# Attention rounds in another order: the second-pass unit goes first and its masks open the bank, two units' probabilities meet v in one block

## The chip, the cores and the metric

The kernel runs on one core of a Trainium2 chip. The metric is the device time of one execution in microseconds; the median over several runs is compared. A profiled execution of the same program gives the trace. Engine names are those of the profile: PE is the matrix engine (PEld its weight loads), DVE the vector engine, ACT the scalar engine, POOL GpSimd, SP the sync engine, which here only issues DMAs.

## The reference

A macaron block on x of shape (2, 512, 512): half a gated FFN, attention, half a gated FFN. The first and the last part are not touched by the change. The attention part, cut to what matters:

```python
qkv = clip(einsum('bsd,ed->bse', hidden, w_qkv), -8, 8)
q, k, v = split(qkv, 3, axis=-1)
q, k = layer_norm(q, ...), layer_norm(k, ...)          # over all 512 channels
scores = einsum('bqhd,bkhd->bhqk', q, k) * 16 ** -0.5  # 32 heads of 16 channels
scores = where(rel <= 0, scores + slope[h] * rel, -inf)
probs = softmax(scores, axis=-1)
attn = einsum('bhqk,bkhd->bqhd', probs, v)
x = x + einsum('bsd,ed->bse', attn, w_out)
```

## The kernel before

The 32 heads of the two batches are worked in 16 **groups** G of four heads (`GH`, `NG`). A group goes through two passes. The **first pass** computes query x key scores (`first_scores`, on PE), adds the causal mask on PE with small bf16 products (`mask_first`), and DVE takes each query's maximum (`take_max`, L957 and L954). `shift` (DVE) turns the maxima into two columns, `turn_shift` (PE, L1269) transposes them into PSUM bank TB, `take_shift` (ACT, L715) copies them to `m_t`, and `load_shift` (four small DMAs, L440) puts them as two more contraction rows into the operand ring. The **second pass** computes key x query scores with the maximum already subtracted (`second_scores`, L1227), masks them (`mask_second`), ACT takes the exponent into `probs` (`exp`, L707; four buffers), and PE multiplies with v (`probs_v`, L1287) into the one bank PV. `vext` has a column of ones, so a head's block is 17 wide, and each of the four heads of a group writes its own 32 partitions of PV (`tile_position=(0, 32*s)`). `take_output` (ACT, L723) copies PV out, `turn_output` (PE, L1300) transposes it into TB, and `normalise_output` (DVE) divides.

Each pass of a group is cut into five **units** (`UNITS_A`, `UNITS_B`) of 1024 score columns, in two PSUM banks. The units of a **step** s are done in five **rounds** i; step s has the first pass of group s and the second pass of group s - 2, so steps 0 and 1 have only first units and steps 16 and 17 only second ones. The same order of rounds is written out on every engine; each engine works strictly in that order.

PSUM has three **slots** of two banks for the units. `place_units` deals them out in turn, first unit, second unit, first unit and so on, so that each unit takes over the slot of the unit three places earlier. `slot_free` is the wait for that one: for a first unit that was a second unit (its `exp`), for a second unit a first one (its `take_max`). In the last two steps second units alternate between two slots.

From step 11 on the finished output of batch 0 is projected: `attn_turn` (PE, L1309) at the end of steps 11 to 14, `attn_high` (ACT) and `attn_low` (DVE), and in round 1 of steps 12 to 15 `project` (PE, L1324, L1325, L1331: 12 matmuls) into a slot of the same three ("Y"), which `attn_added` (DVE, L869) frees.

Before the attention, SP writes q and k of each 128-token tile t to DRAM (`write_staged`, L411, 1 MB per tile, 8 tiles) and reads them back per two groups as a **quad** (`load_quad`, L429: eight DMAs, 212 rows of 8 KB, 1.7 MB) into a ring of three. All of these, and the shifts, go through SP's one queue in the order of `attention_loads`. The v product of tile t (`v_product`, 12 matmuls) is done for tiles 0 to 2 before step 0, and for the others inside steps 0 and 1 (`V_AT`).

## Time and profile before

| | us |
|---|---|
| median of 3 runs | 792.21 (791.66 to 792.69) |
| the profiled execution, its own time | 792.61 |
| its span, first to last instruction | 790.7 |
| stretch of steps 0 and 1 (from the first scores) | 318.7 to 341.5 |
| step 2 | 341.5 to 361.9 |
| steps 3 to 11 | 361.9 to 457.9 |
| steps 12 to 15 | 457.9 to 522.3 |
| steps 16 and 17 | 522.3 to 541.5 |
| what follows (rest of the attention output, second FFN) | 541.5 to 790.7 |

The time of the profiled execution is 1.9 us more than its span; what is worked out on the span is read with that added. A step begins at its first score matmul on PE. In a view of stretches, PEclk is the mean granted clock of PE as a share of 2.4 GHz, so that 0.50 is 1.2 GHz, and DMA share is the mean busy share of the core's 16 DMA engines.

### The profile page before, as it was taken

Reading aid. Unit: us, or ns where it says so; the run is one execution under the profiler, and the core shown is the slowest. Engines: PE = TensorE matmul, PEld = TensorE weight load, DVE = VectorE, ACT = ScalarE, POOL = GpSimd, SP = SyncE. Lnnn points to the kernel's source line nnn. Section 1 sums busy time; section 2 is a strip of 40 time slices with the busy share of each in tenths; the row PEclk is TensorE's granted clock in tenths of the full one; section 3 lists DMA queues with packets and bytes.
Section 4 is the critical chain, followed back from the end, with each engine's and each line's share of the span. In section 5 each row is a group of like instructions: output and inputs, shape, how many; then the busy total and the mean of one; then the engine's idle time right before and its main releaser. Section 6 shows DMA issues by size and latency. Waiting matters only on the chain.

```text
span 790.7 us, 10792 instructions
## 1 busy us (share of the span) xinstructions
PE 743.4 (94%) x4346; PEld 558.1 (71%) x4346; DVE 312.9 (40%) x507; ACT 229.3 (29%) x364; POOL 264.3 (33%) x240
## 2 busy tenths in 40 slices
PE   3999999999999999859999988889999999999998
PEld 1788888888888888634444445546788888888886
DVE  6422121131155765546666655473631121131111
ACT  4421210112201366124555634375412210022200
POOL 4665630075455466000000200130365540075400
PEclk9999999999999999968999999999999999999999
DMA  7122200021222046660444440010022200021011
GB/s 269 51 81 80 94 27 0 1 80 55 92 77 84 1 140 158 199 189 10 90 91 92 90 113 20 2 42 1 27 80 80 93 27 1 0 80 55 14 53 54
DMA packets 19490, 55.24 MB, mean 70 GB/s; under 512 B 2736, under 2 KB 3248, under 8 KB 17712
## 3 DMA queue, kind: packets, MB, share of 16 engines
q1 hardware_dynamic: 19440, 54.54, 23.8%
q8 instruction: 35, 0.57, 0.3%
q14 instruction: 15, 0.12, 0.0%
HBM read 43.79 MB, written 11.80 MB: 70 GB/s over the span
## 4 chain that ended last, share of the span: by engine, by line
PE 89%; DVE 4%; issue 2%; DMA 2%; ACT 1%; POOL 1%; SPq 1%; ACTq 0%
PE ps L1050 22%; PE ps L1052 22%; PE ps L1051 22%; PE ps L1287 7%; PE ps L1227 4%; PE ps L1214 3%; DVE row_max L957 3%; PE ps L1240 3%; PE ps L1300 1%; PE ps L1324 1%; PE ps L1070 1%; PE ps L1325 1%; DMA x<-x_in 1%; PE ps L1331 1%; PE ps L1139 1%
## 5 line engine op out<-in xcount | busy, mean ns | idle before, releaser
L1050 PE MATMUL ps<-xt_hi,gu_hi 128*128 128x512 f32 x448 | 175.8, 392 | 0.4 <-issue 0.2
L1052 PE MATMUL ps<-xt_lo,gu_hi 128*128 128x512 f32 x448 | 175.3, 391 | 0.0
L1051 PE MATMUL ps<-xt_hi,gu_lo 128*128 128x512 f32 x448 | 174.6, 390 | 0.0
L558 POOL TENSOR_TENSOR act_lo<-act_f,act_hi 128x512 fp32r<-128x512 f32 x56 | 72.9, 1301 | 180.2 <-ACT act_hi L655 180.0
L880 DVE TENSOR_TENSOR act_f<-ps,silu_g 128x512 f32<-128x512 f32 x56 | 38.7, 691 | 222.7 <-PE ps L1052 134.7
L645 ACT ACTIVATE silu_g<-ps 128x512 f32<-128x512 f32 x56 | 33.5, 599 | 300.4 <-PE ps L1052 300.4
L707 ACT ACTIVATE probs<-ps 128x1024 f32<-128x1024 f32 x80 | 82.0, 1025 | 94.9 <-PE ps L1240 94.8
L542 POOL TENSOR_TENSOR gu_lo<-raw,gu_hi 128x1024 fp32r<-128x1024 f32 x28 | 69.4, 2479 | 111.2 <-ACT gu_hi L629 73.1
L957 DVE TENSOR_REDUCE row_max<-ps 128x2 f32<-128x768 f32 (+1 forms) x96 | 80.3, 866 | 57.8 <-PE ps L1240 57.8
L1050 PEld LDWEIGHTS ps<-xt_hi,gu_hi 128*128 128x128 f32 x448 | 84.1, 188 | 18.9 <-issue 1.7
L1051 PEld LDWEIGHTS ps<-xt_hi,gu_lo 128*128 128x128 f32 x448 | 84.1, 188 | 17.9
L1052 PEld LDWEIGHTS ps<-xt_lo,gu_hi 128*128 128x128 f32 x448 | 84.1, 188 | 18.0
L1051 PE MATMUL ps<-wd_hi,act_lo 128*128 128x512 f32 x224 | 88.1, 393 | 0.0
L1050 PE MATMUL ps<-wd_hi,act_hi 128*128 128x512 f32 x224 | 88.0, 393 | 0.0
L1052 PE MATMUL ps<-wd_lo,act_hi 128*128 128x512 f32 x224 | 87.3, 390 | 0.0
L869 DVE SCALAR_TENSOR_TENSOR x<-ps,x 128x512 f32<-128x512 f32 x40 | 27.6, 690 | 117.7 <-PE ps L1052 117.6
L1287 PE MATMUL ps<-probs,vext 128*17 128x384 f32 (+3 forms) x512 | 62.6, 464 | 0.1
L1227 PE MATMUL ps<-ring 54*128 54x512 f32 (+3 forms) x256 | 39.1, 364 | 18.7 <-DVE row_max L957 11.3
L1214 PE MATMUL ps<-ring 52*128 52x512 f32 (+3 forms) x256 | 41.2, 382 | 9.9 <-DVE x L869 7.3
L1214 PEld LDWEIGHTS ps<-ring 52*128 52x128 f32 x256 | 21.5, 195 | 39.3 <-issue 20.7
L1050 PEld LDWEIGHTS ps<-wd_hi,act_hi 128*128 128x128 f32 x224 | 42.0, 188 | 9.6
L1052 PEld LDWEIGHTS ps<-wd_lo,act_hi 128*128 128x128 f32 x224 | 42.1, 188 | 9.1
(104 smaller groups left out, 891.6 us busy)
## 6 DMA issues: line engine op xcount, KB each, us to landing
raw<-w_gu SPq DMA_DIRECT2D x28, 512.0 KB, 3.2
stacks<-staged SPq DMA_DIRECT2D x32, 256.0 KB
raw<-w_down SPq DMA_DIRECT2D x28, 256.0 KB, 2.6
ring<-stacks SPq DMA_DIRECT2D x16, 288.0 KB
ring<-stacks SPq DMA_DIRECT2D x16, 256.0 KB
raw<-w_qkv SPq DMA_DIRECT2D x6, 512.0 KB, 3.2
ring<-stacks SPq DMA_DIRECT2D x16, 176.0 KB
x<-x_in SPq DMA_DIRECT2D x8, 256.0 KB, 7.4
```

What stands on the lines that cost most here:

```text
L542: nc.gpsimd.tensor_tensor(lo, v, hi.bitcast(F32), ALU.subtract).then_inc(piece_lo, 1)
L558: nc.gpsimd.tensor_tensor(act_los[f][:, slot_of(c), at], act_fs[f][:, n % 2, :], act_his[f][:, slot_of(c), at].bitcast(F32), ALU.subtract) ...
L645: nc.scalar.activation(silu_gs[f][:, n % 2, :], ps[:, 2 * (n % 2), :], ACT.Silu).then_inc(silu_done, 1)
L707: nc.scalar.activation(probs[:, idx % PROBS, 0:2 * w].rearrange("p (e n) -> p e n", e=2), ps[:, bank:bank + 2, 0:w], ACT.Exp).then_inc(exp ...
L880: nc.vector.tensor_tensor(act_fs[f][:, n % 2, :], ps[:, 2 * (n % 2) + 1, :], silu_gs[f][:, n % 2, :], ALU.mult).then_inc(act_f_ready, 1)
L957: last = nc.vector.tensor_reduce(row_max[:, G % 2, :, j, qt], ps[:, bank:bank + 2, col:col + w], mybir.AxisListType.X, ALU.max)
L1050: nc.tensor.matmul(dst, w[0], v[0], start=first, stop=False)
L1051: nc.tensor.matmul(dst, w[1], v[0], start=False, stop=False)
L1052: return nc.tensor.matmul(dst, w[0], v[1], start=False, stop=last)
L1214: nc.tensor.matmul(ps[:, bank + e, col:col + w].rearrange("p (t n) -> p t n", n=P), ring[p][rows, 0, qt, block_of(G, j), :], ring[p][rows, ...
L1227: nc.tensor.matmul(ps[:, bank + e, col:col + w].rearrange("p (t n) -> p t n", n=P), ring[p][rows, 1, kc, block_of(G, j), :], ring[p][rows, ...
L1287: last = nc.tensor.matmul(ps[32 * s:32 * s + VW, PV, kc * P:S], vext[:, b, kc, head_of(G, e, j), :], probs[:, (NU * G + i) % PROBS, e * wi ...
```

## The change

Seven edits, in the words of the code:

1. On PE, a round is now: second unit (`mask_second`, then `second_scores`), then first unit (`first_scores`, `mask_first`). Slots are dealt out in that order too. It was: both scores, then both masks, the first unit ahead of the second.
2. The masks of a second unit carry the `start` flag and the scores add to them; the signal `b_filled` sits on the last score matmul. The number of matmuls is the same.
3. `probs_v` is called for units (0, 1) at the end of round 2, for (2, 3) at the end of round 4, and for (4) in round 0 of the next step; within a call the matmuls are sorted by key block. It was (0, 1) in round 3, (2) in round 4, (3) and (4) in rounds 0 and 1 of the next step.
4. `turn_output` opens round 3; `take_output` is in round 0 (it was round 2); in step 1 `turn_shift` and `take_shift` of group 0 are in round 1 (it was round 3).
5. `attn_added` follows `take_max` of round 1 (it followed that of round 2).
6. The v product of tile 3 is done before step 0, those of 4 to 7 inside the steps; banks 6 and 7 change places.
7. SP's order: both first quads come right after the writes of tiles 0 to 3, then the writes of tiles 4 and 5, the shift of group 0, the writes of 6 and 7, the shift of group 1, and only then quad 2. It was: quad 0 after tile 3, quad 1 after tile 5, all writes before the first shift, quad 2 right after the shift of group 0. From step 4 on the order is as it was.

```diff
-PV_AT = {3: (0, 1), 4: (2,)}
-PV_LATE = {0: 3, 1: 4}
+PV_AT = {2: (0, 1), 4: (2, 3)}
...
-V_AT = {(0, 0): 3, (0, 2): 4, (0, 4): 5, (1, 0): 6, (1, 2): 7}
+V_FIRST = 4
+V_AT = {(0, 0): 4, (0, 2): 5, (0, 4): 6, (1, 1): 7}
...
         for i in range(NU):
+            if s >= 2:
+                place(("B", s - 2, i), taken % 3 if s < NG else 1 + taken % 2)
+                taken += 1
             if s < NG:
                 place(("A", s, i), taken % 3)
-                taken += 1
-            if s >= 2:
-                place(("B", s - 2, i), taken % 3 if s < NG else 1 + taken % 2)
                 taken += 1
...
-                for t in range(TILES):
+                for t in range(QT):
                     write_staged(t)
-                    if t in (3, 5):
-                        load_quad(t // 2 - 1)
+                load_quad(0)
+                load_quad(1)
+                write_staged(QT)
+                write_staged(QT + 1)
                 for s in range(1, NG + 1):
                     load_shift(s - 1)
                     if s == 1:
+                        write_staged(QT + 2)
+                        write_staged(QT + 3)
+                    if s == 2:
                         load_quad(2)
                     if s >= 4 and s % 2 == 0 and s // 2 + 1 < QUADS:
                         load_quad(s // 2 + 1)
...
-                    if i == (3 if s == 1 else 1) and 0 <= s - 1 < NG:
+                    if i == 1 and 1 <= s <= NG:
                         take_shift(s - 1)
-                    if i == 2 and s >= 3:
+                    if i == 0 and s >= 3:
                         take_output(s - 3)
...
-                    if i == 2 and 0 <= s - 1 - FIRST_OUT < QT:
+                    if i == 1 and 0 <= s - 1 - FIRST_OUT < QT:
                         attn_added(0, s - 1 - FIRST_OUT)
...
             def second_scores(G, i):
                 p, bank = phys_of(quad_of(G)), 2 * slot_of_unit["B", G, i]
-                if i == 0:
-                    pe.wait_ge(shift_loaded[G % 2], 64 * (G // 2 + 1))
-                slot_free(("B", G, i))
...
-                                         start=col == 0, stop=False, skip_group_check=True)
+                                                start=False, stop=True, skip_group_check=True)
+                last.then_inc(b_filled, 1)
...
             def mask_second(G, i):
 
+                if i == 0:
+                    pe.wait_ge(shift_loaded[G % 2], 64 * (G // 2 + 1))
+                slot_free(("B", G, i))
...
-                for i in units:
-                    parts = segments(UNITS_B[i], False)
-                    width = sum(w for _, _, _, w in parts)
-                    for kc, j, col, w in parts:
+                parts = [(i, part) for i in units for part in segments(UNITS_B[i], False)]
+                for i, (kc, j, col, w) in sorted(parts, key=lambda p: p[1][0]):
...
             for s in STEPS:
                 for i in range(NU):
+                    if i == 3 and s >= 3:
+                        turn_output(s - 3)
+                    if s >= 2:
+                        mask_second(s - 2, i)
+                        second_scores(s - 2, i)
                     if s < NG:
                         first_scores(s, i)
-                    if s >= 2:
-                        second_scores(s - 2, i)
-                    if s < NG:
                         mask_first(s, i)
-                    if s >= 2:
-                        mask_second(s - 2, i)
+                    if i == 1 and 1 <= s <= NG:
+                        turn_shift(s - 1)
                     if (s, i) in V_AT:
                         v_product(V_AT[s, i])
...
+                    if i == 0 and s >= 3:
+                        probs_v(s - 3, (NU - 1,))
                     if i == 1 and 0 <= s - 1 - FIRST_OUT < QT:
                         project(0, s - 1 - FIRST_OUT)
-                    if i in PV_LATE and s >= 3:
-                        probs_v(s - 3, (PV_LATE[i],))
-                    if i == 3 and s >= 3:
-                        turn_output(s - 3)
                     if i in PV_AT and s >= 2:
                         probs_v(s - 2, PV_AT[i])
```

## Rows read from the trace of the kernel before

**Rows 1.** The page: the span, and one line of the DMA issues.

```profile
span 790.7 us, 10792 instructions
...
stacks<-staged SPq DMA_DIRECT2D x32, 256.0 KB
```

**Rows 2.** Stretches: length, busy of the engines, PEclk, DMA share, GB/s.

```profile
318.70:341.50 22.80, 22.52 (x137) 15.97 (x137) 14.62 (x21) 1.04 (x2) 0.98 (x1) 0.93 0.63 202
341.50:361.90 20.40, 11.68 (x90) 6.27 (x89) 7.59 (x11) 5.61 (x7) 0.00 (x0) 0.58 0.57 142
361.90:457.90 96.00, 87.16 (x987) 47.46 (x985) 65.19 (x102) 53.82 (x66) 4.74 (x2) 1.00 0.42 83
457.90:522.30 64.40, 55.96 (x499) 31.76 (x498) 33.31 (x51) 26.15 (x33) 2.37 (x1) 0.92 0.14 29
522.30:541.50 19.20, 17.28 (x180) 8.46 (x178) 12.30 (x23) 16.57 (x23) 7.10 (x9) 1.00 0.13 43
541.50:790.70 249.20, 245.83 (x1092) 201.34 (x1092) 60.98 (x95) 41.17 (x71) 88.84 (x62) 1.00 0.13 45
```

**Rows 3.** Timeline of PE, 399 to 408 us, rounds 3 to 1: start, us.

```profile
399.99 0.50 PE L1227 MATMUL ps<-ring 54*128 54x384 f32 x4 [0.99 <-DVE row_max L957]
...
401.35 1.05 PE L1287 MATMUL ps<-probs,vext 128*17 128x512 f32 x8
...
403.36 1.04 PE L1287 MATMUL ps<-probs,vext 128*17 128x384 f32 x8
404.33 0.49 PE L1214 MATMUL ps<-ring 52*128 52x512 f32 x2
...
405.30 1.04 PE L1287 MATMUL ps<-probs,vext 128*17 128x384 f32 x8
...
407.22 0.33 PE L1269 MATMUL ps<-ident_r,mcols 128*128 128x128 f32 x1
407.48 0.63 PE L1287 MATMUL ps<-probs,vext 128*17 128x256 f32 x8
```

**Rows 4.** Groups by line and shape, 340 to 545 us: busy, mean ns.

```profile
L707 ACT ACTIVATE probs<-ps 128x1024 f32<-128x1024 f32 x80 | 82.0, 1025 | 94.9 <-PE ps L1240 94.8
L957 DVE TENSOR_REDUCE row_max<-ps 128x2 f32<-128x1024 f32 x28 | 34.3, 1225 | 20.1 <-PE ps L1240 20.1
...
L1287 PEld LDWEIGHTS ps<-probs,vext 128*17 128x17 f32 x512 | 14.6, 97 | 23.0 <-issue 20.6 <-ACT probs L707 0.4
```

**Rows 5.** Timeline of SP's queue, steps 4 and 6: start, us.

```profile
376.70 2.56 SPq L440 DMA_DIRECT2D ring<-m_t  x4
...
397.91 2.56 SPq L440 DMA_DIRECT2D ring<-m_t  x4
```

**Rows 6.** Stretches around quads 2, 3 and 4, columns as in rows 2.

```profile
359.20:376.70 17.50, 16.52 (x182) 8.67 (x178) 11.22 (x16) 8.98 (x11) 0.00 (x0) 0.97 0.01 2
380.30:393.30 13.00, 12.02 (x137) 6.25 (x131) 8.89 (x16) 6.60 (x9) 0.00 (x0) 1.00 0.72 136
...
401.50:413.70 12.20, 11.22 (x129) 5.93 (x123) 8.29 (x15) 6.16 (x8) 0.00 (x0) 1.00 0.77 145
413.80:421.80 8.00, 7.02 (x89) 3.86 (x83) 5.32 (x7) 4.73 (x6) 0.00 (x0) 1.00 0.02 4
```

**Rows 7.** The chain that ended last, 339 to 350 us: start, us.

```profile
342.80 6.56 DMA ring<-m_t
```

**Rows 8.** Timeline of PE, before step 0 and in step 12.

```profile
318.71 0.49 PE L1214 MATMUL ps<-ring 52*128 52x512 f32 x2 [2.58 <-issue]
...
461.33 0.45 PE L1324 MATMUL ps<-wo_hi,at_hi 128*128 128x512 f32 x1
...
464.28 0.62 PE L1287 MATMUL ps<-probs,vext 128*17 128x256 f32 x8
...
467.79 0.50 PE L1214 MATMUL ps<-ring 52*128 52x384 f32 x4 [1.82 <-DVE x L869]
...
469.48 1.91 PE L1287 MATMUL ps<-probs,vext 128*17 128x512 f32 x8
```

More of the change, by code:

```diff
@@ L371, in v_bank @@
         def v_bank(t):
-            return (4, 5, 0)[t] if t < 3 else 6 + t % 2
+            return (4, 5, 0)[t] if t < 3 else 6 + (t + 1) % 2
         def piece_source(p):
@@ L944, in _ @@
             z_normalise(2 * TILES - 1)
-            for t in range(3):
+            for t in range(V_FIRST):
                 take_v(t)
@@ L1163, in v_product @@
                 elif t < 5:
-                    pe.wait_ge(z_taken, 2 * TILES - 1 + t % 2)
+                    pe.wait_ge(z_taken, 12 + t)
                 else:
@@ L1179, in _ @@
                     turn_z(n - 3)
-            for t in range(3):
+            for t in range(V_FIRST):
                 v_product(t)
-                turn_z(2 * TILES - 3 + t)
+                if t < 3:
+                    turn_z(2 * TILES - 3 + t)
             def free(unit):
@@ L1226, in second_scores, with causal @@
                         rows = slice(ROWS * e, ROWS * e + SHIFTED)
-                        nc.tensor.matmul(ps[:, bank + e, col:col + w].rearrange("p (t n) -> p t n", n=P),
-                                         ring[p][rows, 1, kc, block_of(G, j), :],
-                                         ring[p][rows, 0, kc:QT, block_of(G, j), :],
-                                         start=col == 0, stop=False, skip_group_check=True)
-            def causal(bank, first, count, every, half, at, width):
+                        last = nc.tensor.matmul(ps[:, bank + e, col:col + w].rearrange("p (t n) -> p t n", n=P),
+                                                ring[p][rows, 1, kc, block_of(G, j), :],
+                                                ring[p][rows, 0, kc:QT, block_of(G, j), :],
+                                                start=False, stop=True, skip_group_check=True)
+                last.then_inc(b_filled, 1)
+            def causal(bank, first, count, every, half, at, width, opens):
                 for h in range(2):
@@ L1242, in causal @@
                                                 part.unsqueeze(1).broadcast_to([ROWS, count, width[h]]),
-                                                start=False, stop=h == 1, skip_group_check=True)
+                                                start=opens and h == 0, stop=not opens and h == 1,
+                                                skip_group_check=True)
                 return last
@@ L1257, in mask_second @@
                 causal(2 * slot_of_unit["B", G, i], diagonals[0], len(parts), max(diagonals[-1] - diagonals[0], P),
-                       before_half, (0, 0), (ROWS, P)).then_inc(b_filled, 1)
+                       before_half, (0, 0), (ROWS, P), True)
             def turn_shift(G):
@@ L1263, in turn_shift @@
                 if G == 0:
-                    pe.wait_ge(v_clipped, TILES)
+                    pe.wait_ge(v_clipped, TILES - 1)
                 if G >= 3:
@@ L1280, in probs_v @@
                 pe.wait_ge(exp_done, NU * G + units[-1] + 1)
-                for i in units:
-                    parts = segments(UNITS_B[i], False)
-                    width = sum(w for _, _, _, w in parts)
-                    for kc, j, col, w in parts:
-                        for e in range(2):
-                            s = 2 * j + e
-                            last = nc.tensor.matmul(ps[32 * s:32 * s + VW, PV, kc * P:S], vext[:, b, kc, head_of(G, e, j), :],
-                                                    probs[:, (NU * G + i) % PROBS, e * width + col:e * width + col + w],
-                                                    start=kc == 0, stop=i == NU - 1, skip_group_check=True,
-                                                    tile_position=(0, 32 * s))
+                parts = [(i, part) for i in units for part in segments(UNITS_B[i], False)]
+                for i, (kc, j, col, w) in sorted(parts, key=lambda p: p[1][0]):
+                    width = sum(part[3] for part in segments(UNITS_B[i], False))
+                    for e in range(2):
+                        s = 2 * j + e
+                        last = nc.tensor.matmul(ps[32 * s:32 * s + VW, PV, kc * P:S], vext[:, b, kc, head_of(G, e, j), :],
+                                                probs[:, (NU * G + i) % PROBS, e * width + col:e * width + col + w],
+                                                start=kc == 0, stop=i == NU - 1, skip_group_check=True,
+                                                tile_position=(0, 32 * s))
                 last.then_inc(pv_step, len(units))
@@ L1349, in _ @@
                     if (s, i) == (1, 4):
-                        pe.wait_ge(v_clipped, TILES - 1)
+                        pe.wait_ge(v_clipped, TILES)
                         keep_warm(WARM, PV).then_inc(warmed, 1)
-                    if i == (3 if s == 1 else 1) and 0 <= s - 1 < NG:
-                        turn_shift(s - 1)
+                    if i == 0 and s >= 3:
+                        probs_v(s - 3, (NU - 1,))
                     if i == 1 and 0 <= s - 1 - FIRST_OUT < QT:
                         project(0, s - 1 - FIRST_OUT)
-                    if i in PV_LATE and s >= 3:
-                        probs_v(s - 3, (PV_LATE[i],))
-                    if i == 3 and s >= 3:
-                        turn_output(s - 3)
                     if i in PV_AT and s >= 2:
@@ L1367, in _ @@
                         turn(2, TURNS_AT[s, i])
-            for i in PV_LATE:
-                probs_v(NG - 1, (PV_LATE[i],))
+            probs_v(NG - 1, (NU - 1,))
             def last_attention(j):
```

2 lines of the change are left out of this document (1 added, 1 removed).

## Prediction

> **What bounds the kernel now.** The diff touches the attention alone, so I first cut the trace into stretches [rows 2]. Read the length of each, then PE's busy time, PEclk and the DMA share. Steps 3 to 11 take 96.0 us, 10.67 a step; steps 12 to 15 take 64.4, or 16.1 a step; step 2 takes 20.4 at a mean clock of 0.58; the 249.2 us behind are not touched. So 223 us of a 790.7 us span [rows 1, 2] can move.
>
> Next the timeline of one step [rows 3]. A round without extras is 0.97 us (404.33 to 405.30: two units' scores and masks). The v block of unit 2, with two of the four column groups at work, takes 403.36 to 404.33, also 0.97; the block of units 0 and 1, with four, has the same length (1.05 with its tail) for twice the streams. And at 399.99 a second unit has stood 0.99 us for `take_max`: its slot belonged to the first unit just before it, and one maximum over 1024 columns takes 1.23 us [rows 4]. With a smaller such wait of 0.15 to 0.3 in round 2 these stalls are about 1.3 us a step. PE's own work is thus 10.6 - 1.3 = 9.3 us.
>
> Third, the DMA queue. In step 6 the shift goes out at 397.91 and quad 4 behind it; the 16 engines are 0.77 busy to 413.7 and then quiet [rows 5, 6], 15.8 us from the shift. Quad 3 needed 16.6 (376.70 to 393.3). Quad and next shift are both wanted two steps on, at the start of the step: step 6 begins at 404.33 - 10.6 = 393.7, only 0.4 us after quad 3. So before, PE and the queue are nearly level: this is what the reader should keep, as a step that gets cheaper on PE runs into the queue.
>
> Fourth, the start. The chain [rows 7] has the shift of group 0 landing 6.56 us after its last issue, at 349.4, behind the writes of tiles 6 and 7. Last, steps 12 to 15: PE stands 1.82 us for `attn_added` (467.79), and the v block that follows takes 1.91 instead of 1.05 us [rows 8, 3], at the lower clock.
>
> **Part by part.**
>
> *Order of units and slots (edits 1, 2).* A second unit now waits for the maximum of two rounds earlier, a first one for the exponent of the unit just before it. From one second unit's last score to the next first unit lie a first unit and a second one, about 1.0 us; the exponent takes 1.03 [rows 4] and some 0.1 of signals. So 1.3 us of stalls go and 0.15 comes back in each of two rounds: -1.0. The masks are as many as before; as openers I price them at 0, bounds 0 and 0.1 a round. DVE's work stays inside: 65.2 of 96.0 us [rows 2] are 7.2 a step.
>
> *Blocks of v (edit 3).* Unit 3's block moves into unit 2's: four column groups at work, -0.97 a step, 16 times. Bounds: 0.97, as the (0, 1) block shows, and 0, if 16 streams queue up.
>
> One rule of the Trainium skill speaks against this: "TensorE: Matmul & The Clock Gate", Part 3, "What overlaps and what doesn't", says a weight load overlaps running matmuls only when its row group differs, and all four blocks here use all rows. By it, eight more loads of 97 ns would leave 0.2 of the 0.97. The row is against it: the (0, 1) block has eight loads of 97 ns and ends in about 1.0 us [rows 3, 4].
>
> *A step on PE alone* is then 10.6 - 1.3 + 0.3 - 0.97 = 8.65, say 8.7 us.
>
> *The queue, steps 4 to 11.* Nothing in edit 7 changes it here. From a step's start to its shift is 4.2 us before (393.7 to 397.91). Round 0 now holds unit 4's block (0.63 with its tail, rows 3; 0.56 without) instead of unit 3's (0.97), and the exponent no longer waits for a first unit's part: 3.65. From the shift to the end of the quad 16.2, the mean of the two; 0.3 for the next shift's last packets. Two steps cannot be shorter than 3.65 + 16.2 + 0.3 = 20.15, though PE needs 17.4. So PE stands some 2.7 us once every two steps. After 2.58 and 1.82 us of idling [rows 8] the clock fell in this trace (0.93 and 0.92 in rows 2, and 1.91 for 1.05), and the fall would lie on the 3.65 us. There a block goes from 1.05 to 1.91; some 3 us at 1.2 GHz cost 1.2, and not every time: 1.0. Two steps: 21.15, against 21.2 before. The gain of edits 1 to 3 is eaten here.
>
> *The start (edits 4, 6, 7).* Tile 3's product fills the 2.58 us before 318.71 and runs at full clock; step 0 stays at 318.9, with one product fewer behind it. `turn_shift` of group 0 comes two rounds and two products earlier, some 8.5 us, so its last issue is near 334 instead of 342.8 [rows 7]. It then waits for the queue, in which 2.1 MB (8 x 256 KB, rows 1) now stand behind it: at 202 GB/s [rows 2] 10.4 us. It lands at 349.4 - 10.4 = 339.0. PE is through step 1 at about 337 (318.9 + 22.8, less a product of 2.95 and the slow start). The wait now stands ahead of step 2's first unit too, which used to go before it: PE has nothing for 2 us, and ACT and DVE wait with it, instead of the 8.7 us of the 20.4 without matmuls in rows 2. The eight writes behind the shift take SP some 5 us to issue (0.6 each, rows 5), to 340, and the shift of group 1 is due at 341: nothing late. Quad 1 is wanted at step 2 only and comes earlier. But quad 2 has the same bytes ahead of it: it was through at 359.2 [rows 6] and cannot be earlier, and the shift of group 2 is behind it. Step 4 starts at 360.0. It was 361.9 + 10.6 = 372.5.
>
> *Steps 4 to 11* are four pairs: 360.0 + 4 x 21.15 = 444.6 for step 12, which was 457.9. Quad 7 is issued in step 12 and steps 12 and 13 are long enough for it (20.15 against 24.2).
>
> *Steps 12 to 15 (edit 5 too).* `project` is 461.33 to 464.28, 2.95 us [rows 8]; `attn_turn` 0.6, an estimate from the four transposes of about that size. The second unit of round 3 takes Y's slot; `attn_added` (0.7) now runs while PE does round 2 and the (0, 1) block: hidden, and 1.3 if that cover were gone. A step is 8.35 + 2.95 + 0.6 + 0.2 = 12.1, the last one 11.5: 47.8 against 64.4. The low clock goes with the stall.
>
> *Steps 16 and 17.* ACT is busy 16.6 of 19.2 us [rows 2] and keeps its work; slots still alternate. 18.7, bounds 17.5 and 19.2.
>
> *Sum.* 444.6 + 47.8 + 18.7 = 511.1; it was 541.5. With 249.2 the span is 760.3, with 1.9 outside it 762. The profiled execution is 0.4 above the median, so against 792.2 the same 762 stands.
>
> **The rivals.**
>
> A, *the queue does not bind*. Shifts overtake quads or quads go faster once PE is out of the way; then eight steps take 8.7: 360.0 + 69.6 = 429.6, 15 us less, 747. For it: nothing in before tests it. Against: the 6.56 us of rows 7. The Trainium skill ("DMA: Bandwidth & Descriptors", "Queues, rings and completion order") has each DMA engine take descriptors in ring order, which also speaks against it; the row agrees.
>
> B, *the low clock stays on* for two stretches each time, as in step 2, where 1.2 GHz lasted well past the idling (0.58 over 20.4 us). The shift is 0.6 to 1.0 later per pair: +3 to +4, 766.
>
> C, *the v blocks do not merge* (the rule above): hidden in steps 4 to 11, 0.78 in each of six later steps: +4.7, 767.
>
> D, *the first shift comes no earlier*, because SP is held up issuing the writes behind two quads. Step 2 then starts at 349.4, quad 2 goes out in it some 4 us on, +16.2: step 4 at 370, 772.
>
> E, *slower: the clock stays at 1.2 GHz*. A block at 1.91 for 1.05 means that each us at that level gives 0.45 back. 30 us of gain are gone after some 65 us more of it, of the 172 between 339 and 511. With all of them a step of 8.7 takes 15.8 and one of 12.1 takes 22.0: 339 + 10 x 15.8 + 88 + 22 + 249 + 2 = 858; with the 65, no change. Against: steps 3 to 11 ran at 1.00 with a stall of 0.99 in each [rows 2, 3].
>
> **The numbers.** What a measurement can tell from no change is about 0.2%, 1.6 us. Forecast (757 to 765) 0.48; A 0.09; B 0.17; C 0.08; D 0.08; E 0.04; mixtures 0.06. A range from 753 to 773 leaves out most of A and E. Faster: all but E and an unforeseen wait of its size, 0.94; same 0.02; slower 0.04.
>
> **What would show it.** Right: L1227's waits end with DMA ring<-m_t every second step, about 2.5 us each, and L957 is gone from them; two steps of 3 to 11 take 20 to 21.5 us; step 4 starts at 359 to 362; PEclk is under 1.00 in steps 3 to 11 and 1.00 in 12 to 15; L1287 in x16 blocks of about 1.05; a step of 12 to 15 takes 12. Wrong: steps of 8.7 throughout (A), v blocks near 1.8 (C), the first L1227 at 349 (D), `probs` as the releaser of more than 0.5 us a step, or new waits for `attn_added`.

## The result

The changed kernel takes 762.41 us (median of 4 runs, 761.64 to 763.41) against 791.97 (791.66 to 792.69) beside it: a ratio of 0.9626, 95% interval 0.9610 to 0.9643. The profiled execution has a span of 759.9 us. The forecast was 762 by code time and 760.3 by span. The total is right, but two of its terms were off by 4 us each in opposite directions, so it is read here stage by stage.

First the stretches, cut where the steps begin, with the columns of [rows 2]: from 318.70, where step 0 began before, to its new start at 320.87, steps 0 and 1, step 2, step 3, steps 4 to 11, steps 12 to 15, steps 16 and 17, and the untouched rest.

```profile
318.70:320.87 2.17, 0.47 (x3) 0.07 (x2) 0.69 (x1) 0.00 (x0) 1.26 (x1) 1.00 0.71 136
320.87:340.20 19.33, 17.76 (x127) 12.61 (x128) 14.05 (x20) 1.55 (x2) 0.00 (x0) 1.00 0.60 184
340.20:352.16 11.96, 7.33 (x102) 4.12 (x103) 7.85 (x13) 5.17 (x6) 0.00 (x0) 0.92 0.66 206
352.16:364.09 11.93, 11.68 (x115) 6.09 (x113) 5.99 (x9) 5.87 (x7) 0.00 (x0) 0.65 0.55 103
364.09:444.61 80.52, 71.32 (x881) 39.20 (x882) 60.32 (x92) 46.92 (x59) 4.72 (x2) 0.94 0.50 98
444.61:492.67 48.06, 46.00 (x500) 28.28 (x502) 32.15 (x50) 25.32 (x33) 2.38 (x1) 1.00 0.20 41
492.67:510.70 18.03, 14.46 (x171) 7.44 (x171) 12.60 (x23) 15.39 (x23) 7.34 (x9) 1.00 0.13 47
510.70:759.90 249.20, 245.75 (x1092) 201.26 (x1092) 59.42 (x95) 41.13 (x71) 88.83 (x62) 1.00 0.13 45
```

The last row has the length of its counterpart in [rows 2] to the hundredth, so all of the 30.8 us lies ahead of it. Step 4 begins at 364.1 instead of 372.5 (8.4 us), steps 4 to 11 take 80.5 instead of 85.4 (4.9), steps 12 to 15 take 48.1 instead of 64.3 (16.3), steps 16 and 17 18.0 instead of 19.2 (1.2).

More than half of the gain is thus in steps 12 to 15. In the kernel before, PE's waits from 341 to 541 us have this line:

```profile
PE ps L1214 <- DVE x L869: 7.3, 4, 1.8
```

Four times, once in each of these steps, PE stood for `attn_added`. In the changed kernel no such wait is left there. PE's idle time in the four steps went from 8.4 us (64.40 less 55.96 busy, [rows 2]) to 2.1 (48.06 less 46.00), and its busy time fell by 10.0 us. The low clock is part of that: a mean of 0.92 over 64.4 us is some 10 us at 1.2 GHz, which is an estimated 5 us lost, and the four steps now run at 1.00.

Now one step on PE, to be held against [rows 3] (start, us, line; L1230 is the second unit's scores, L1220 the first's, L1244 the masks, L1294 v):

```profile
403.61 0.26 PE L1244 MATMUL ps<-before_half,ident_half 64*128 64x64 bf16 x4 [0.29 <-DMA ring<-m_t]
403.68 0.51 PE L1230 MATMUL ps<-ring 54*128 54x512 f32 x2
404.02 0.41 PE L1220 MATMUL ps<-ring 52*128 52x512 f32 x2
404.26 0.26 PE L1244 MATMUL ps<-after_half,ident_half 64*128 64x128 bf16 x4
404.45 0.63 PE L1294 MATMUL ps<-probs,vext 128*17 128x256 f32 x8
...
407.33 1.05 PE L1294 MATMUL ps<-probs,vext 128*17 128x512 f32 x8
...
410.60 0.50 PE L1220 MATMUL ps<-ring 52*128 52x256 f32 x4 [0.24 <-ACT probs L712]
...
411.21 1.06 PE L1294 MATMUL ps<-probs,vext 128*17 128x384 f32 x16
412.20 0.26 PE L1244 MATMUL ps<-before_half,ident_half 64*128 64x64 bf16 x4
```

The step is 8.6 us. Three things are to be seen. A round is 0.84 us (403.61 to 404.45), where it was 0.97. The 0.99 us behind `take_max` has gone, and 0.24 behind an exponent came. And the sixteen v matmuls of two units take 1.06 us, as long as the eight of one unit took (1.04, [rows 3]).

Then the waits of PE, 338 to 515 us: engine and line, what it waited for, us in total, times, longest.

```profile
PE ps L1244 <- DMA ring<-m_t: 10.8, 6, 3.8
PE ps L1220 <- ACT probs L712: 4.5, 16, 0.7
PE ps L1277 <- DVE mcols L976: 2.1, 2, 1.4
PE ps L1294 <- ACT probs L712: 1.6, 2, 0.9
PE ps L1244 <- DVE row_max L962: 1.1, 2, 0.8
```

The stall behind the maximum is all but gone (it was 5.9 us in six steps). The wait for the shift, `ring<-m_t`, is now the largest, as forecast: 5.6 of its 10.8 us lie from step 4 to the start of step 12, the other 5.2 at the starts of steps 2 and 3. The queue of [rows 5, 6] is the new bound. One place of it, with the issue of a shift (first fence, SP's timeline) and the end of the wait two steps on (second fence, PE's), which is for the next shift, behind the quad:

```profile
367.19 2.56 SPq L440 DMA_DIRECT2D ring<-m_t  x4
```

```profile
383.39 0.26 PE L1244 MATMUL ps<-before_half,ident_half 64*128 64x64 bf16 x4 [2.20 <-DMA ring<-m_t]
```

Step 4 begins at 364.09; 3.10 us later the shift of its round 1 goes out with the quad behind it, and 16.20 us after that PE may go on. It had stood 2.20 us, and the granted clock was 1.2 GHz from 384.36 for 6.83 us. A wait of 2.31 us for the same queue two pairs of steps later, ended at 423.13, was not followed by a low clock: the length of one wait does not settle it.

### The profile page after: what moved, and what is told of

It is laid out like the page before. It is cut to its first block, busy times and chain, and to the rows that moved or that the text cites. A ratio compares the mean times of both kernels' runs of the same rounds, so it can differ in the third digit from the quotient of the medians.

```text
span 759.9 us, 10792 instructions
## 1 busy us (share of the span) xinstructions
PE 720.2 (95%) x4346; PEld 548.1 (72%) x4346; DVE 311.9 (41%) x507; ACT 226.3 (30%) x364; POOL 264.8 (35%) x240
## 4 chain that ended last, share of the span: by engine, by line
PE 83%; DMA 5%; DVE 3%; ACT 3%; SPq 3%; issue 2%; POOL 1%; ACTq 0%; DVEq 0%
PE ps L1055 23%; PE ps L1057 23%; PE ps L1056 23%; DMA ring<-m_t 4%; PE ps L1294 3%; PE ps L1244 2%; PE ps L1220 2%; ACT probs L712 2%; SPq L440 2%; PE ps L1230 1%; PE ps L1331 1%; SPq L411 1%; DMA x<-x_in 1%; PE ps L1332 1%; PE ps L1338 1%
## 5 line engine op out<-in xcount | busy, mean ns | idle before, releaser
L712 ACT ACTIVATE probs<-ps 128x1024 f32<-128x1024 f32 x80 | 80.3, 1024 | 68.0 <-PE ps L1230 68.0
L1056 PEld LDWEIGHTS ps<-wd_hi,act_lo 128*128 128x128 f32 x224 | 42.1, 188 | 8.9
L1294 PE MATMUL ps<-probs,vext 128*17 128x256 f32 (+3 forms) x512 | 46.8, 463 | 1.6 <-ACT probs L712 1.6
L1220 PE MATMUL ps<-ring 52*128 52x512 f32 (+3 forms) x256 | 37.6, 353 | 6.3 <-ACT probs L712 4.5
L547 POOL TENSOR_TENSOR wo_lo<-raw,wo_hi 128x1024 fp32r<-128x1024 f32 x2 | 4.7, 2360 | 109.7 <-ACT wo_hi L634 109.7
```

The costliest lines, as they stand in the source:

```text
L547: nc.gpsimd.tensor_tensor(lo, v, hi.bitcast(F32), ALU.subtract).then_inc(piece_lo, 1)
L712: nc.scalar.activation(probs[:, idx % PROBS, 0:2 * w].rearrange("p (e n) -> p e n", e=2), ps[:, bank:bank + 2, 0:w], ACT.Exp).then_inc(exp ...
L1056: nc.tensor.matmul(dst, w[1], v[0], start=False, stop=False)
L1220: nc.tensor.matmul(ps[:, bank + e, col:col + w].rearrange("p (t n) -> p t n", n=P), ring[p][rows, 0, qt, block_of(G, j), :], ring[p][rows, ...
L1294: last = nc.tensor.matmul(ps[32 * s:32 * s + VW, PV, kc * P:S], vext[:, b, kc, head_of(G, e, j), :], probs[:, (NU * G + i) % PROBS, e * wi ...
```

## The experiments

Twelve kernels, all timed beside the kernel before on the same chip; every ratio is to it. The changed kernel was not timed beside them, so two changed kernels are told apart by their ratios' intervals (the changed kernel's is 0.9610 to 0.9643), and where these overlap only the steps of the traces are compared. Four of them ("thin") leave part of the work out, to free the queue: of quads 3 to 7 only the first quarter of each row is moved, so that later groups compute on partly stale q and k. All instructions and their sizes on PE, ACT and DVE stay.

### Is the queue the bound of steps 4 to 11?

`thin_quads`, on the changed kernel, and `before_thin_quads`, the same edit on the kernel before:

```diff
+                        whole = ring[p][rows, a].rearrange("p t k n -> p (t k n)").bitcast(F32)
+                        size = 512 if Q >= RINGS else KC * S
-                        sp.dma_start(ring[p][rows, a].rearrange("p t k n -> p (t k n)").bitcast(F32),
-                                     stacks[b, a, 2 * i + e, row:row + n].bitcast(F32)).then_inc(quad_loaded[p], 16)
+                        sp.dma_start(whole[:, 0:size],
+                                     stacks[b, a, 2 * i + e, row:row + n, 0:size].bitcast(F32)).then_inc(quad_loaded[p], 16)
```

> The changed kernel, but of quads 3 to 7 only a quarter of each row is moved (the rest of the ring keeps older values, so the scores of groups 6 to 15 are not the reference's); the count of DMAs is the same. If the queue binds steps 4 to 11 of the changed kernel (80.5 us from 364.1 to 444.6), they now run at PE's own pace, 8.6 to 8.7 us each, some 69.5: 11 us less, 751. If PE or ACT binds them and the quads only happen to end near, 762 as before, 760 at the least.

> The kernel before with the same thinned quads 3 to 7 (the same part left out). If PE's stall for the maximum bound it and not the queue, steps 3 to 11 stay at 10.6 us and the time at 792 within 0.5. If the queue was already binding, it gains several us.

Measured: 754.41 us (753.68 to 760.26), ratio 0.9540, 95% 0.9502 to 0.9577, which is 8.0 us below the changed kernel; and 791.91, ratio 0.9994 (0.9984 to 1.0005), no difference. Five steps of `thin_quads`, columns as above:

```profile
371.38:414.18 42.80, 41.54 (x551) 23.17 (x551) 34.62 (x56) 28.34 (x36) 0.00 (x0) 1.00 0.10 29
414.18:425.66 11.48, 9.74 (x113) 5.20 (x115) 8.49 (x12) 6.59 (x9) 2.37 (x1) 0.85 0.15 41
```

A step is 8.56 us, five times in a row, and no wait for `ring<-m_t` is left from step 4 on. Steps 4 to 11 take 73.3 us instead of 80.5, and step 4 begins 1.3 us earlier (362.8). Rival A's condition, that nothing holds PE but its own work, holds here and gives the gain; in the changed kernel it does not hold, so rival A is refuted. In the kernel before, the same thinning gave nothing: its steps stayed at 10.6 us. The queue became the bound by the change and was not one before. The 8.0 us fell short of the 11 expected because step 10 took 11.48 and step 11 10.51. That is another thing, in the second row, and it is found in DVE and POOL (timeline of `thin_quads`, 414 to 417 us):

```profile
414.38 2.37 POOL L549 TENSOR_TENSOR wo_lo<-raw,wo_hi 128x1024 fp32r<-128x1024 f32 x1 [94.83 <-ACT wo_hi L636]
415.03 1.76 DVE L977 CAST mcols<-row_max 128x16 fp32r<-128x16 f32 x1
417.05 0.19 PEld L1279 LDWEIGHTS ps<-ident_r,mcols 128*128 128x128 f32 x1 [0.83 <-DVE mcols L978]
```

A cast of 16 columns, 0.17 us elsewhere, takes 1.76 us here and ends 0.04 us after the POOL operation that began before it. PE waits behind it, and the granted clock is 1.2 GHz from 418.17 for 3.41 us. It comes again in step 11 (426.53, 1.75 us). The changed kernel has the same pair at 421.68 (1.72 us), where PE stands for the queue anyway, and at 432.63 (1.75 us) in step 11, which took 12.86 us with PE at 1.2 GHz from 435.56 for 3.41; a third, at 493.53, is in step 16. The kernel before has none. The Trainium skill ("SBUF — State Buffer", "Who interferes with whom") says that VectorE and GpSimd share one pair of ports as an exclusive lock, which a cast in a two-port mode takes, and that the later one blocks till the other is through; these rows agree (the cast ends with the POOL operation), though no row names the mode that this cast takes. `best`, below, moves the POOL operation away from the cast, and step 10 is short.

### A way round the queue that leaves nothing out

`quads_in_halves` does all the work. Each of quads 3 to 7 goes out as two halves of four DMAs, the first ahead of the shift of its even step, the second behind it:

```diff
-            def load_quad(Q):
+            def load_quad(Q, halves=(0, 1)):
...
-                for e in range(2):
+                for e in halves:
...
+                    split = s >= 4 and s % 2 == 0 and s // 2 + 1 < QUADS
+                    if split:
+                        load_quad(s // 2 + 1, (0,))
                     load_shift(s - 1)
...
-                    if s >= 4 and s % 2 == 0 and s // 2 + 1 < QUADS:
-                        load_quad(s // 2 + 1)
+                    if split:
+                        load_quad(s // 2 + 1, (1,))
```

> The changed kernel; in steps 4, 6, 8, 10 and 12 SP issues the first four DMAs of the quad ahead of the step's shift and the other four behind it. All work is done. If what binds steps 4 to 11 is that the quad starts only after the shift (3.1 us into the step, plus 2.6 of issue) and the next shift stands behind all of it, then half a quad (6.6 us) is through before the step ends at 8.6, and the other half before the next one ends: steps at PE's pace, 8 to 11 us less, 752 to 754. If the engines' share of one half delays the shift of the same step past 8.6 us, each step gets a wait of its own: 760 or slower.

Measured: 757.15 us (754.57 to 759.53), ratio 0.9558, 0.9539 to 0.9577: 5 us faster than the changed kernel, with intervals that do not meet. Steps 5 to 9, at full volume:

```profile
372.29:415.07 42.78, 41.53 (x550) 23.15 (x551) 34.61 (x56) 28.35 (x36) 0.00 (x0) 1.00 0.52 102
```

This is the PE-only step again, 8.56 us, with 3.5 times the bytes of `thin_quads` (102 against 29 GB/s, DMA share 0.52 against 0.10). So the quads' bytes by themselves cost PE nothing; their place in the queue did. A quad could only go out behind a shift that comes 3.1 us into the step, while its ring buffer is free late in the step before, and the next shift then stood behind all of it. The edit changes both, half of the quad goes out earlier and only half stands ahead of the next shift; which of the two counts more was not run apart. SP's timeline shows the first half going out at 378.96 and the second at 386.70, 7.7 us apart:

```profile
378.96 1.54 SPq L429 DMA_DIRECT2D ring<-stacks  x4
...
386.70 1.54 SPq L429 DMA_DIRECT2D ring<-stacks  x4
```

### The order of the two units

`first_ahead` puts the first unit ahead of the second again, on PE and in the dealing of slots, and leaves the rest. `first_ahead_thin` is the same with thinned quads, so that PE alone sets the step.

```diff
-                    if s >= 2:
-                        mask_second(s - 2, i)
-                        second_scores(s - 2, i)
                     if s < NG:
                         first_scores(s, i)
                         mask_first(s, i)
+                    if s >= 2:
+                        mask_second(s - 2, i)
+                        second_scores(s - 2, i)
```

> The changed kernel with the first unit ahead of the second again, in each round and in the dealing of slots; masks still open the second units, v blocks, start and projection as changed. If the order is worth 1.3 us a step on PE but steps 4 to 11 are bound by the queue, two steps need 2 x 9.9 = 19.8 us of PE against 20.1 of the queue: nearly nothing there, and some 1.3 to 2 in each of steps 2, 3 and 12 to 15: plus 7 to 10, 771. If the order matters everywhere: plus 16 or more, 778.

> The run before it, with the thinned quads too (same part left out). With the queue out of the way the order shows its whole price: steps 4 to 11 at 9.9 instead of 8.6 us, 10 us above the thinned changed kernel there and 7 to 10 in the other steps: 768 to 771 where that one has 751. If the order is worth nothing, both thinned kernels are alike.

Measured: 764.42 us (763.08 to 764.84), ratio 0.9647 (0.9632 to 0.9662); and 757.08 (755.02 to 758.48), ratio 0.9555 (0.9531 to 0.9580). Both missed their expectations of 771 and 768 to 771; neither interval is clear of the kernel that it is to be held against (0.9610 to 0.9643 for the first, 0.9502 to 0.9577 for the second), so the price of the order is read from the steps. Waits of PE in `first_ahead_thin` from 362 us on, and one of them on its timeline:

```profile
PE ps L1246 <- DVE row_max L964: 8.5, 16, 0.6
```

```profile
407.82 0.34 PE L1246 MATMUL ps<-before_half,ident_half 64*128 64x128 bf16 x4 [0.53 <-DVE row_max L964]
```

The wait for the maximum does come back, but as 0.53 us, not as the 0.99 of [rows 3], and a step is 9.03 us instead of 8.56. The order is worth 0.47 us a step, about half of what the forecast gave it. What shortened the stall even in the old order must then be among the other edits. The likely one is that a first unit's masks now follow its own scores directly, so that `take_max` starts earlier; this was argued and not run by itself. With the queue in place the order is worth nothing in steps 4 to 11 (80.6 against 80.5 us); it shows in steps 12 to 15 (52.0 against 48.1), but step 4 begins 2.3 us earlier, at 361.8. Without the queue it gives nothing over steps 4 to 11 either (72.9 us in `first_ahead_thin`, 73.3 in `thin_quads`): in the old order the cast and the POOL operation never meet (no cast over 0.3 us from 400 us on), and its steps 10 and 11 take 9.0 and 9.6 us instead of 11.5 and 10.5. What the new order saves in the other six steps, that meeting takes back.

### The masks as openers

`masks_close_thin` has the second unit's scores open the bank and its masks close it, as before, with thinned quads:

```diff
-                                                start=False, stop=True, skip_group_check=True)
-                last.then_inc(b_filled, 1)
+                                                start=col == 0, stop=False, skip_group_check=True)
...
-                        mask_second(s - 2, i)
                         second_scores(s - 2, i)
+                        mask_second(s - 2, i)
```

> The changed kernel with thinned quads 3 to 7 (that part left out) and the masks of the second units behind their scores again, with the signal on the masks; the second unit still goes first. Beside the thinned changed kernel, 754.4 with steps of 8.56: if the place of the masks makes a round 0.84 instead of 0.97 us and lets the exponent start earlier, steps are 9.2 to 9.4 and steps 12 to 15 12.8: plus 8 to 9, 763. If the masks' place is worth nothing, as the prediction priced it: 754 and steps of 8.56.

Measured: 759.34 us (757.2 to 761.5), ratio 0.9585 (0.9566 to 0.9604). Five steps take 43.93 us against the 42.80 of `thin_quads`: 8.79 a step, +0.23, less than expected. Round 1 of a step, scores first, from the v block's end to the transpose of the shift (L1278):

```profile
402.60 0.50 PE L1235 MATMUL ps<-ring 54*128 54x512 f32 x2
402.94 0.26 PE L1248 MATMUL ps<-before_half,ident_half 64*128 64x64 bf16 x4
403.01 0.48 PE L1222 MATMUL ps<-ring 52*128 52x512 f32 x2
403.33 0.26 PE L1248 MATMUL ps<-after_half,ident_half 64*128 64x128 bf16 x4
403.53 0.33 PE L1278 MATMUL ps<-ident_r,mcols 128*128 128x128 f32 x1
```

It is 0.93 us long, against 0.84 for the same round of `thin_quads` (398.35 to 399.19), with the masks first: with masks ahead, the scores start 0.07 us after them. Edit 2 was priced at 0 with bounds of 0 and a loss of 0.1 a round; it is a gain, 0.09 in such a round and 0.23 in a step. The medians are 4.9 us apart, but the intervals overlap (0.9502 to 0.9577 for `thin_quads`). In the traces 3.1 us of it lie before step 4 (step 3 took 13.1 us, with 1.2 GHz from 352.73 on), which was not resolved, and steps 4 to 11 as a whole are alike (73.5 against 73.3), since step 10 is 1.4 us shorter.

### The blocks of v

`v_apart` keeps the place of the v product of units 2 and 3 but calls it as two blocks in a row. `v_two_rounds` does unit 2 at the end of round 3 and unit 3 at the end of round 4, two column groups at work in each:

```diff
-                        probs_v(s - 2, PV_AT[i])
+                        for units in ((0, 1),) if i == 2 else ((2,), (3,)):
+                            probs_v(s - 2, units)
```

```diff
-PV_AT = {2: (0, 1), 4: (2, 3)}
+PV_AT = {2: (0, 1), 3: (2,), 4: (3,)}
```

> The changed kernel with the v products of units 2 and 3 one behind the other, as two blocks. If a block costs 0.97 us and is covered by the queue in steps 4 to 11: plus 0.97 in each of steps 12 to 15 and less in 16 and 17, where ACT is busy, 4 to 5.5 in all, 767. If the queue hides nothing: 16 x 0.97 = 15 more, 778. If joining the blocks saved nothing: 762.4.

> The changed kernel with the v product of unit 2 at the end of round 3 and that of unit 3 at the end of round 4, a round of scores between them. If what joins the blocks is that they stand next to each other on PE, each costs 0.97 us again: plus 0.97 in steps 12 to 15 (12.1 to 13.1) and in steps 2 and 3, a step of 8.56 becomes 9.5 but two of them still fit under the queue's 20.1 in steps 4 to 11: plus 5 to 6, 768. If the place doesn't matter to PE at all: 762.4, with steps 12 to 15 at 12.1.

Measured: 764.07 us (762.38 to 765.09), ratio 0.9644 (0.9631 to 0.9656); and 762.6 (759.74 to 767.89, 6 runs), ratio 0.9632 (0.9603 to 0.9661). The expectation of 767 for `v_apart` missed; of its branches, the one by which joining the blocks saves nothing (762.4) is the nearest, and its interval overlaps with the changed kernel's. So does that of `v_two_rounds`, which missed its 768; its total is that of the branch by which the place does not matter, but its steps are not. The block of `v_apart`, and the three of a step of `v_two_rounds` with the queue's wait behind them:

```profile
412.36 1.07 PE L1294 MATMUL ps<-probs,vext 128*17 128x384 f32 x16
413.36 0.26 PE L1244 MATMUL ps<-before_half,ident_half 64*128 64x64 bf16 x4
```

```profile
416.47 1.04 PE L1294 MATMUL ps<-probs,vext 128*17 128x384 f32 x8
...
418.37 1.05 PE L1294 MATMUL ps<-probs,vext 128*17 128x384 f32 x8
420.63 0.26 PE L1244 MATMUL ps<-before_half,ident_half 64*128 64x64 bf16 x4 [1.21 <-DMA ring<-m_t]
```

Two blocks called one behind the other take 1.07 us together; the four column groups' first matmuls begin at 412.36, .37, .38 and .39. For units 2 and 3 the sorting by key block is worth nothing that shows, adjacency is what counts: a block issued later runs beside the one before it if it uses other column groups. This is the strongest evidence against rival C. The rule quoted with it in the prediction, "TensorE: Matmul & The Clock Gate", Part 3, of the Trainium skill, is not what this trace shows for column groups: the loads of the second group begin at 412.36, while the first one's matmul (412.36, 0.50 us) runs, and all use the same 128 rows.

Apart by a round, the second block does cost PE time, 0.55 us a step (9.11 in even steps, 12.66 instead of 12.11 in steps 13 to 15), not 0.97: it covers the wait for the exponent in round 4 (from 364 us on, PE's waits for `probs` at L1220 fall from 3.7 us to 0.7). And in total it costs nothing. Steps 12 to 15 lose 2.2 us, but steps 4 to 11 gain 2.3 (78.2 us). PE's idle time at the queue is at most 1.2 us there and the clock stayed at 2.4 GHz through all of them, which is worth 1.0 us in the pair of steps 6 and 7; and the cast does not meet the POOL operation there, which shows in the pair of steps 10 and 11 (19.9 us instead of 21.4). The forecast took 0.97 off each of 16 steps on PE for this edit and gave it back to the queue in steps 4 to 11; bringing unit 3's block into unit 2's gave in time nothing that these runs can tell from zero, which is to some 2 us.

### `attn_added` a round later

```diff
-                    if i == 1 and 0 <= s - 1 - FIRST_OUT < QT:
+                    if i == 2 and 0 <= s - 1 - FIRST_OUT < QT:
```

> The changed kernel with attn_added behind the maximum of round 2 again. If freeing Y's slot early is needed: the second unit of round 3 waits some 0.5 us in each of steps 12 to 15, plus 2, 764.5; with a fall of the clock as before, 1.5 more a step, up to 770. If the work between (round 2, a v block, the transposes) covers it either way: 762.4 and no wait for L874.

Measured: 765.43 us (762.44 to 768.29), ratio 0.9664 (0.9644 to 0.9684). Steps 12 to 15 take 12.59 us each, +0.48, with this on PE in each of them:

```profile
467.64 0.34 PE L1244 MATMUL ps<-before_half,ident_half 64*128 64x128 bf16 x4 [0.42 <-DVE x L874]
```

The expectation of 764.5 was met within 1 us. So edit 5 is worth 0.5 us a step, not the 1.3 that the forecast put on losing the cover. Of the 1.8 us that PE stood in the kernel before, the rest is covered by what edits 3 and 4 put between round 2 and round 3: the v block of units 0 and 1 (465.59) and the four transposes of `turn_output` (466.57 to 467.2). The clock stayed at 2.4 GHz in these steps; in the kernel before it fell behind the wait of 1.8 us. No run brings that wait back whole, so the 16.3 us of steps 12 to 15 are not taken apart further.

### The order of the loads

`old_loads` gives the changed kernel SP's old order; `new_loads_alone` gives the kernel before the new one. The edit is edit 7 backwards and forwards.

```diff
-                for t in range(QT):
+                for t in range(TILES):
                     write_staged(t)
-                load_quad(0)
-                load_quad(1)
-                write_staged(QT)
-                write_staged(QT + 1)
+                    if t in (3, 5):
+                        load_quad(t // 2 - 1)
...
-                        write_staged(QT + 2)
-                        write_staged(QT + 3)
-                    if s == 2:
                         load_quad(2)
```

> The changed kernel with SP's order of before (all eight writes ahead of the first shift, quad 1 after tile 5, quad 2 after the first shift). If the queue's order made the start: the first shift lands near 349 again instead of 340, step 4 starts near 369 instead of 364, plus 5, 767. If all of the 8.4 us by which step 4 came earlier is this order: 771. If it came from PE's side (turn_shift and the v products): 762.

> The kernel before with SP's new order alone. The first shift is issued at 340.7 as before, but two writes fewer are ahead of it: it lands near 344.5 instead of 349.4. Quad 2 then ends near 367, and step 4 starts there instead of at 372.5: 5 us less, 787. If the first shift isn't the limit or quad 2 comes too late for step 4: 792 or more.

Measured: 766.28 us (765.12 to 770.06), ratio 0.9682 (0.9662 to 0.9702), as expected (767), with step 4 at 368.4; and 791.53 (787.64 to 793.89, 12 runs), ratio 0.9993 (0.9982 to 1.0004), where 787 was expected. PE in `old_loads`:

```profile
349.25 0.34 PE L1239 MATMUL ps<-before_half,ident_half 64*128 64x64 bf16 x4 [12.46 <-DMA ring<-m_t]
```

With the old order the first shift is back at 349.3, and PE stands 12.46 us for it. The loss in total is 4 us and not 9, since by then all other loads are in: steps 2 and 3 take 19.1 us there instead of 23.9. In the kernel before, the new order brought step 4 from 372.5 to 367.4 in the profiled execution, which was the fastest of the twelve (787.64). The median shows none of it: in the kernel before, this edit alone gives nothing that can be told from zero. Where the other eleven lost it was not seen, since only one was profiled; this stays open.

### The two repairs together, and a third

`best` is `quads_in_halves` with two more edits: `split_high` moves from the end of its step to round 2, so that POOL's `wo_lo` does not meet the cast; and tile 7 is written behind the shift of group 4, so that the shift of group 1 need not wait for it.

```diff
                     load_shift(s - 1)
                     if s == 1:
                         write_staged(QT + 2)
-                        write_staged(QT + 3)
...
+                    if s == 5:
+                        write_staged(QT + 3)
...
+                    if i == 2 and s in WO_AT:
+                        for n in range(QT):
+                            act.wait_ge(written[n], WRITES * B)
+                        split_high(WO_PIECES[WO_AT[s]])
...
```

> Quads in halves around the shift, as before, and two things that the runs pointed to. The split of the next weights on ACT moves from a step's end to behind the exponent of round 2, so that POOL's 2.38 us part doesn't meet DVE's small cast (1.75 us beside it, 0.17 otherwise): if the two hold each other up, step 10 goes from 11.5 to 8.6 us. And the write of tile 7 goes behind the shift of group 4, so that the shift of group 1 lands near 349 instead of 352 and the low clock in step 2 is shorter: 2 us. In all 5 below the halved quads: 752. If the cast was slow for another reason and the queue gives nothing: 757.

Measured: 759.88 us (758.8 to 761.36), ratio 0.9592 (0.9580 to 0.9605): 2.7 us slower than `quads_in_halves`, where 752 was expected. Both edits did what they were for: step 10 is 8.57 us, not 11.49, and step 4 begins at 362.2, not 363.7. But the late write of tile 7 cost more than it gave, on SP (first fence) and PE (second):

```profile
379.24 3.32 SPq L411 DMA_DIRECT2D stacks<-staged  x4
388.41 0.75 SPq L429 DMA_DIRECT2D ring<-stacks  x2
```

```profile
397.94 0.34 PE L1248 MATMUL ps<-before_half,ident_half 64*128 64x64 bf16 x4 [7.32 <-DMA ring<-m_t]
```

Quad 4 is the first of batch 1 and `load_quad` waits for all four tiles of its batch. The writes of tile 7 landed at 388.34, and the quad's first half went out 0.07 us later, instead of at 378.96. PE stood 7.32 us for the shift behind it, and the clock was at 1.2 GHz from 393.85 for 13.65 us. Halves with `split_high` moved and tile 7 left alone was not run. It is the version these runs point to; the best one measured is `quads_in_halves`.

## Why the prediction was right, and where it was not

**The PE-only step: right in total.** 8.65 to 8.7 was forecast, 8.56 measured (in `thin_quads`). Inside it the parts were mis-sized: the order 0.47 instead of 1.0, the merged v 0.55 instead of 0.97, the masks +0.23 gained instead of 0. Their sum, 1.25, is 0.8 short of the fall from 10.6 to 8.56. Effects taken out one at a time need not add up, and the masks' place behind the first unit's own scores was in none of these runs. That the sum of such parts came out within 0.1 us is in part luck.

**The queue as the new bound: right, shown.** "PE stands some 2.7 us once every two steps" was 2.20, 0.29, 2.31 and 0.82. "Two steps" were forecast at 21.15 us and took 19.4, 20.2, 19.5 and 21.4. Two terms were off. From a step's start to its shift is 3.10 us, not 3.65, as a round became 0.84 us long. The clock was charged 1.0 per pair; behind the queue's wait it fell in one pair of the first three (PEclk 0.83 there and 1.00 beside it):

```profile
364.09:383.45 19.36, 16.67 (x222) 9.24 (x224) 14.94 (x25) 11.00 (x14) 0.00 (x0) 1.00 0.48 93
383.45:403.68 20.23, 19.43 (x224) 10.46 (x224) 13.27 (x20) 11.37 (x14) 0.00 (x0) 0.83 0.46 89
403.68:423.20 19.52, 16.67 (x224) 9.26 (x224) 15.93 (x24) 11.90 (x15) 2.17 (x1) 1.00 0.48 93
```

The fall costs PE 2.8 us of busy time in its pair, but the pair is only 0.8 longer, since most of that time PE would have stood for the queue anyway. The term from shift to wanted data (16.2 + 0.3) measured 16.2 and 16.3. The fourth pair is as long as forecast for a reason that the forecast did not have, the cast of step 11 and the low clock behind it. The four pairs together took 4.1 us less than forecast.

**"Nothing late" at the shift of group 1: wrong.** Step 0 began at 320.9 and not at 318.9: with tile 3's product ahead of it, it came 2.2 us later than before. The last issue of the first shift was then at 336.2 (forecast: near 334), but it landed at 340.1 for 339.0, so D is refuted. But the eight writes behind it were said to take SP "some 5 us to issue", to 340. SP's timeline and the chain:

```profile
336.85 8.21 SPq L411 DMA_DIRECT2D stacks<-staged  x8
345.10 3.07 SPq L440 DMA_DIRECT2D ring<-m_t  x4
```

```profile
338.17 0.56 SPq L411
338.78 1.24 SPq L411
...
347.56 4.45 DMA ring<-m_t
```

They took 8.21, the last five 1.2 us each, and the shift of group 1 went out at 345.10 and landed at 352.0. PE stood 3.78 us for it, the clock was at 1.2 GHz from 350.22 for 10.24 us, and step 3 took 11.93 us. Step 4 began at 364.1 instead of 360.0: +4.1, and outside the 359 to 362 that the forecast gave as a sign of being right. Quad 2, from which the forecast worked out its 360.0, did not set it: it had landed at 362.2 and the shift behind it at 363.0, and PE has no wait for the queue at the start of step 4. `best`, where tile 7 is not in the way, began it at 362.2.

**Steps 12 to 15: right.** 47.8 forecast, 48.06 measured, at full clock; a step of 12.1 is 12.11 in three of the four. The 8.35 that the forecast starts from there is not worked out in it. **Steps 16 and 17:** 18.7 against 18.0, within the bounds.

**The rivals.** A is refuted by `thin_quads` and the waits. B happened in part: 10.24 us at 1.2 GHz once, then 6.83 and 3.41 (the last behind the cast of step 11), and a little of it is in the sum. C is refuted by the x16 block and by `v_apart`. D and E are refuted by the stretches. The two 4.1 us errors cancel. With only one of them the result would have been 758 or 766 to 767, inside the range; that the single number was met this closely is chance.

## What to carry to other kernels

When two resources are nearly level, work out the period of each before adding up what is saved on one: here savings of 2 us a step on PE ran into a DMA queue, and an edit of PE's work (the v product) was then worth nothing that could be measured, while issuing the same bytes as two halves around the urgent small transfer gave 5 us. Let a large transfer go out as soon as its buffer is free, and not whole ahead of an urgent one. And a moved transfer must be followed to all that waits for it: tile 7's writes were harmless late for one consumer and cost a wait of 7.3 us at another. And small operations on engines off the path can meet when the order changes: the cast beside POOL made step 10 of `thin_quads` 2.9 us longer, and no term had it.

## What the runs showed of the hardware that was not expected

- A 128x16 cast on DVE took 1.72 to 1.76 us instead of 0.17 when a 128x1024 two-input operation on POOL (2.37) had begun before it, in the changed kernel, `thin_quads` and `quads_in_halves`; where the two did not meet (`best`, `v_two_rounds`) no cast there took more than 0.3 us.
- Matmul blocks on disjoint column groups, issued one behind the other, ran side by side: 16 matmuls in 1.07 us (`v_apart`), 8 in 1.04 to 1.05.
- Small bf16 mask matmuls ahead of the scores instead of behind them made a round 0.84 us long instead of 0.93.
- A fall of the clock cost less than it seems where PE is not the bound: 2.8 us more busy time, 0.8 us more time.
- A wait of PE of 2.20 us (ended at 383.39) was followed by 6.83 us at 1.2 GHz, one of 2.31 us (ended at 423.13) by none.
- DMA issues of 256 KB writes on SP went from 0.6 us each to 1.2 from the fourth on (338.78 to 345.05), when eight of them were issued in a row, behind a shift and eight other writes of that size.
